# Two buffers of routed rows with their row numbers copied out, in place of four row buffers that the scatters read

**Profile.** How to read it: one execution, slowest core, us unless ns; L and a number is a source line. 1 busy time by engine, 2 the same in 40 slices (tenths; PEclk the granted TensorE clock), 3 DMA queues, 4 the chain that set the end, 5 groups by cost and what they waited for, 6 DMA issues and landing times.

```text
span 366.4 us, 11684 instructions
## 1 busy us (share of the span) xinstructions
PE 252.6 (69%) x4171; PEld 231.7 (63%) x4171; DVE 275.3 (75%) x744; ACT 225.0 (61%) x454; POOL 233.1 (64%) x224
## 2 busy tenths in 40 slices
PE   0069878787889879649867699899898897510000
PEld 0058767776777768548867698899797796510000
DVE  6168986987787688852799979989988989601971
ACT  1126464764565656416884899999899899321750
POOL 0166336287878687756875658858888878872344
PEclk9999998998796988966989899999999999665555
DMA  8723765677674852465772648577687686104996
GB/s 265 170 65 96 205 174 176 182 214 208 195 213 133 232 170 98 142 206 166 244 242 96 202 157 257 152 277 231 191 280 210 212 305 187 33 29 137 232 209 110
DMA packets 66520, 66.89 MB, mean 183 GB/s; under 512 B 7551, under 2 KB 47777, under 8 KB 66464
## 3 DMA queue, kind: packets, MB, share of 16 engines
q1 hardware_dynamic: 58688, 55.54, 50.8%
q0 software_dynamic: 7776, 10.61, 11.4%
HBM read 31.30 MB, written 14.39 MB: 125 GB/s over the span
## 4 chain that ended last, share of the span: by engine, by line
PE 34%; issue 17%; POOL 13%; DVE 11%; DMA 11%; SPq 7%; ACT 6%; POOLq 0%; DVEq 0%; ACTq 0%
POOL expert_outputs L1303 10%; PE ps L475 9%; PE ps L575 5%; DMA ca<-expert_outputs 5%; PE ps L455 4%; PE ps L584 3%; PE ps L493 3%; PE ps L447 2%; PE ps L446 2%; PE ps L508 2%; DMA expert_outputs<-rowb,xt 2%; PE ps L489 1%; SPq L391 1%; DMA xt<-routed_rows 1%; DMA xa<-in_x 1%
## 5 line engine op out<-in xcount | busy, mean ns | idle before, releaser
L575 PE MATMUL ps<-xtT,wst 128*128 128x128 f32 x640 | 83.2, 288 | 9.2 <-ACT turned L713 3.8
L1268 POOL DMA_INDIRECT routed_rows<-rowb,slots x64 | 67.6, 1057 | 34.1 <-issue 27.2
L575 PEld LDWEIGHTS ps<-xtT,wst 128*128 128x128 f32 x640 | 78.9, 202 | 11.7 <-ACT masked L713 5.1
L629 ACT COPY turned<-ps 32x128 f32<-32x128 f32 x128 | 32.8, 256 | 47.3 <-PE ps L447 45.9
L584 PE MATMUL ps<-wdn,hb 128*128 x320 | 41.4, 289 | 10.4 <-DVE hb L1146 9.0
L584 PEld LDWEIGHTS ps<-wdn,hb 128*128 128x128 f32 x320 | 39.2, 203 | 12.5 <-issue 12.5
L475 PE MATMUL ps<-turned 128*128 128x128 f32 x256 | 41.0, 310 | 6.8 <-issue 6.4
L1245 POOL TENSOR_TENSOR rstd<-ve,halfneg 128x8 f32<-128x8 f32 x11 | 18.5, 1681 | 36.8 <-DVE ve L833 22.0
L475 PEld LDWEIGHTS ps<-turned 128*128 128x128 f32 x256 | 35.4, 214 | 8.4 <-issue 6.9
L1303 POOL DMA_INDIRECT expert_outputs<-rowb,xt x24 | 29.2, 1218 | 10.0 <-issue 7.0
L1109 DVE SCALAR_TENSOR_TENSOR ca<-ps,phT 128x512 f32<-128x512 f32 x40 | 27.3, 682 | 10.7 <-PE ps L575 9.5
(11 more groups left out here) (141 smaller groups left out, 619.0 us busy)
## 6 DMA issues: line engine op xcount, KB each, us to landing
wst<-wmf SPq DMA_DIRECT2D x80, 256.0 KB
turned<-in_v_blocks SPq DMA_DIRECT2D x32, 256.0 KB, 3.2
xt<-routed_rows SPq DMA_DIRECT2D x48, 66.0 KB
xa<-in_x SPq DMA_DIRECT2D x8, 256.0 KB, 3.4
masked<-in_ctx SPq DMA_DIRECT2D x16, 128.0 KB, 3.8
cs<-in_ctx SPq DMA_DIRECT2D x32, 64.0 KB, 3.4
masked<-expert_outputs SPq DMA_DIRECT2D x8, 256.0 KB, 3.4
ca<-expert_outputs SPq DMA_DIRECT2D x8, 256.0 KB, 3.7
```

Source lines behind the costliest of these rows:

```text
L575: mm = pe.matmul(ps[:, 2 * q + k, (2 * i + c) * P:(2 * i + c + 1) * P], wst[p][:, w:w + P], xtT[h][:, (2 * q + i) * P:(2 * q + i + 1) * P] ...
L629: ins = act.copy(qT[i][rows, g * P:(g + 1) * P], PQ[rows, :])
L1268: pool.indirect_dma_start(xg, bass.IndirectOffsetOnAxis(ap=slots[R % 2][:, c:c + 1], axis=0), rowbs[R % 2][:, c * ROW:(c + 1) * ROW], None ...
```

**Timings so far.**

| what | before |
|---|---|
| median of 3 runs (lowest to highest) | 368.46 us (366.49 to 374.3) |
| profiled execution: time, span | 368.14 us, 366.4 us |
| PE, VectorE, ScalarE, GpSimd busy | 252.6, 275.3, 225.0, 233.1 us |
| scatters of outputs (L1303), 80 in four groups | 29.2 + 27.8 + 20.2 + 21.3 us busy |
| GpSimd's share of the chain that ended last | 13%, of which L1303 10% |

**Computes.**

```python
def reference(x, ctx, router_w, router_bias, bank_mag, bank_freq, bank_phase, bank_down, norm_w):
    x = x + retention(_layernorm(x), ctx, ctx)     # 16 heads, causal, decaying
    fx = _layernorm(x)
    scores = jnp.einsum('btd,nd->btn', fx, router_w) + router_bias
    topv, topi = jax.lax.top_k(scores, 2)
    weights = jax.nn.softmax(topv, axis=-1)
    mag = jnp.einsum('td,ndh->tnh', fx, bank_mag)
    freq = jnp.einsum('td,ndh->tnh', fx, bank_freq)
    hidden = jnp.tanh(mag) * jnp.cos(jax.nn.softplus(freq) + 0.1 + bank_phase)
    out_all = jnp.einsum('tnh,nhd->tnd', hidden, bank_down)
    out = weighted sum of the two chosen rows of out_all
    out = out * jax.lax.rsqrt(jnp.mean(out * out, axis=-1, keepdims=True) + EPS) * norm_w
    return x + out
```

**Modification.** The row buffers become two. When a group's rows have arrived, GpSimd copies their eight columns of row numbers into one of four small tiles `xid`, and the scatters take their numbers from there. The loads of group T then wait for that copy and for the turning of group T-2, not for scatters. GpSimd's loop is put in order: copy of group T, second half of the scatters of group T-2, first half of those of group T-1; the last two scatters into `routed_rows` follow the first two copies. The four tiles `q1a, q1b, k1, k2` of the first stage, which lay in one of the row buffers, get space of their own.

```diff
-        products = sb("products", TG * ROW)
-        q1a, q1b, k1, k2 = (products[:, 2 * i * P:2 * (i + 1) * P] for i in range(4))
+        q1a, q1b, k1, k2 = (sb(n, 2 * P) for n in ("q1a", "q1b", "k1", "k2"))
...
-        xt = [sb(f"xt{i}", TG * ROW) for i in range(2)] + [products, rowbs[1]]
+        xt = [sb(f"xt{i}", TG * ROW) for i in range(2)]
+        xid = [sb(f"xid{i}", TG, I32) for i in range(4)]
...
-                if T >= len(xt):
-                    wait_apart(sp, *((o, 8 * QUAD * (T - 2 - par)) for o in o_scattered[par]))
+                wait_apart(sp, (s["idx_copied"], T - 1), (s["xt_turned"], 2 * (T - 1)))
...
-                    sp.dma_start(xt[T % 4][:, i * ROW:(i + 1) * ROW], xg[bass.ds(base, P), :]).then_inc(xt_in[T % 4][i // QUAD], 16)
+                    sp.dma_start(xt[par][:, i * ROW:(i + 1) * ROW], xg[bass.ds(base, P), :]).then_inc(xt_in[par][i // QUAD], 16)
...
             def scatter_outputs(T, par, h):
 
-                wait_apart(pool, (xt_in[T % 4][h], 64 * (T // 4) + 64), (s["o_copied"], 2 * T + h + 1))
-                if T == T_EARLY and h == 0:
-                    wait_apart(pool, *((o, 8 * QUAD * (T_EARLY + 1)) for o in o_scattered[1 - T_EARLY % 2]))
+                wait_apart(pool, (s["idx_copied"], T + 1), (s["o_copied"], 2 * T + h + 1))
                 for t in range(QUAD * h, QUAD * h + QUAD):
-                    pool.indirect_dma_start(yg, bass.IndirectOffsetOnAxis(ap=xt[T % 4][:, t * ROW + P:t * ROW + P + 1].bitcast(I32), axis=0),
+                    pool.indirect_dma_start(yg, bass.IndirectOffsetOnAxis(ap=xid[T % 4][:, t:t + 1], axis=0),
                                             ob[par][:, t * P:(t + 1) * P], None,
                                             bounds_check=K * TOK - 1, oob_is_err=False).then_inc(o_scattered[par][h], 16)
 
-            scatter(NG - 2, 0, 8)
-            scatter(NG - 1, 0, 8)
-            for T in range(NTG):
-                for h in range(2):
-                    scatter_outputs(T, T % 2, h)
+            def tiles(T, par):
+                if t_in(T, 0, NTG):
+
+                    wait_apart(pool, *((x, 32 * (T - par) + 64) for x in xt_in[par]), *((o, 8 * QUAD * (T - 2 - par)) for o in o_scattered[par]))
+                    pool.tensor_copy(xid[T % 4][:, :], xt[par][:, :].rearrange("p (t w) -> p t w", w=ROW)[:, :, P].bitcast(I32)
+                                     ).then_inc(s["idx_copied"], 1)
+                if isinstance(T, int) and T < 2:
+                    scatter(NG - 2 + T, 0, 8)
+                if t_in(T, 2, NTG + 2):
+                    scatter_outputs(T - 2, par, 1)
+                if t_in(T, 1, NTG + 1):
+                    if T - 1 == T_EARLY:
+                        wait_apart(pool, *((o, 8 * QUAD * (T_EARLY + 1)) for o in o_scattered[1 - T_EARLY % 2]))
+                    scatter_outputs(T - 1, 1 - par, 0)
+            tiles_loop(pool, tiles)
```

More of the change, by code:

```diff
@@ L230, in build @@
             phase_ready chosen_done phase_turned phT_ready
-            xt_turned xt_copied mf_done abs_done relu_done tanh_done ln_done sin_done
+            idx_copied xt_turned xt_copied mf_done abs_done relu_done tanh_done ln_done sin_done
             theta_sum turns_done theta_done hid_done down_done o_copied
@@ L239, in build @@
         rows_scattered = [sem(f"rows_scattered{i}") for i in range(2)]
-        xt_in = [[sem(f"xt_in{i}{h}") for h in range(2)] for i in range(len(xt))]
+        xt_in = [[sem(f"xt_in{i}{h}") for h in range(2)] for i in range(2)]
         w_staged = [sem(f"w_staged{i}") for i in range(PAIRS)]
@@ L554, in turn_x @@
             def turn_x(T, par, h):
-                pe.wait_ge(xt_in[T % 4][h], 64 * (T // 4) + 64)
+                pe.wait_ge(xt_in[par][h], 32 * (T - par) + 64)
                 wait(pe, s["xt_copied"], 2 * T + h)
@@ L559, in turn_x @@
                     t = QUAD * h + i
-                    mm = pe.transpose(P_XT[:, i * P:(i + 1) * P], xt[T % 4][:, t * ROW:t * ROW + P], identity)
+                    mm = pe.transpose(P_XT[:, i * P:(i + 1) * P], xt[par][:, t * ROW:t * ROW + P], identity)
                 mm.then_inc(s["xt_turned"], 1)
```

**Estimate beforehand.** The prediction took GpSimd's queue of scatters to bound the kernel from group 1's first outputs to group 9's last. Copies +4.2 us, removed idle time -1.3 us: about +3 us, so 371.5 us, range 367 to 377.

**Outcome.** Run time went down by 0.65%.

The kernel after took 365.51 us as a median (362.82 to 371.94), the kernel before 369.97 us (365.80 to 376.03), each over 20 runs. The ratio is 0.9935, 95% interval [0.9906, 0.9965]: 0.65% faster, some 2.4 us, where about 3 us slower was forecast. Ratios leave out slow executions, over 1.5% above the fastest of the same kernel (the second trace of after, further down, is of one), and the medians do not, so these differ by more, 4.5 us. The profiled execution of after took 362.82 us with a span of 361.0 us; it is the shortest of its 20, so its span is not compared with that of before as a whole, but stage by stage.

What follows compares the result with a forecast made beforehand.

Steps and rivals of the forecast that it cites:

- The kernel is bound by GpSimd's queue of scatters: Tile groups 1 to 9: GpSimd issues 72 scatters back to back, 0.30 us apart, and this queue bounds the kernel.
- seven stand in the full queue: 4.2 us: Ten copies added on GpSimd, 0.6 us each: three fall into stretches ending in other waits, seven cost 4.2 us.
- The strongest way to the other side: Copies on GpSimd hide in issue gaps at 0.2 us each; the 1.3 us pays for seven, time stays 368.5 us.
- The gain is the 1.3 us.: GpSimd's idle time before group 7: earlier loads of group 9's rows remove it, saving 1.3 us.
- The run ahead cannot get past GpSimd: With two output buffers, ScalarE still waits for scatters of group T-2, limiting the earlier loads' gain to 1.3 us.

**Why the prediction was wrong.**

**The cause of the outcome.** The kernel got faster because the loads of routed rows no longer wait for GpSimd's scatters of outputs to land. With that wait put back and all else as after, the ratio to before was 0.9996 [0.9950, 1.0041]; with the wait taken away by seven row buffers, and no copies at all, it was 0.9877 [0.9787, 0.9966]; with the whole change 0.9935 [0.9906, 0.9965]. The kernel before, measured again unchanged, had 0.9960 [0.9918, 1.0002]; all four kernels without the wait that gave a ratio lie under it (0.9859 to 0.9940), and the two others with the wait above it (0.9978 and 0.9996). A load of rows stands on the chain that ended last in all four traces with the wait and in none of the five without. In the five traces without the wait, the scatter stage, from the first scatter of group 1 to the end of the last scatter, took 114.25 to 114.47 us, in the four with it 114.23 to 117.98 us. The means of the three traces of before, one of them with shifted addresses, and of the five without the wait are 115.96 and 114.36 us, a difference of 1.6 us. The ratio stands for 2.4 us, with an interval from 1.3 to 3.5 us; whether the rest is more than the difference between executions stays open. The gain does not need the new addresses of the tiles: with those of before, the change had a ratio of 0.9940 [0.9894, 0.9985].

**"The kernel is bound by GpSimd's queue of scatters", and of the copies "seven stand in the full queue: 4.2 us".** This step failed. The prediction took a queue with no gaps but the issue gaps for a full one. Without the wait the copies cost nothing that can be measured: without copies, with ten and with twenty the stage took 114.35, 114.38 and 114.47 us, as the 72 scatters in it became shorter, from 88.64 to 87.20 and 84.57 us in all. What sets the pace once the wait is gone is the loop of ScalarE, VectorE and TensorE, busy for 24.72, 24.61 and 24.39 of 25.55 us in two groups, 12.8 us each; in that stretch ScalarE waited for no scatter, and GpSimd's lag behind its outputs did not grow (4.7 to 4.8 us in groups 4 to 7). GpSimd needs less than 12.8 us: the last 15 scatters after, with VectorE all but idle, took 0.97 us and a gap of 0.30 us each, which makes 8 x 1.27 = 10.2 us a group. Beside VectorE they took up to 1.83 us, and this stretching gives way when a copy is put in. The strongest way to the other side that the prediction named, copies hidden in the issue gaps at the price of the gain, so that the time stays, was nearly the mechanism; but they hide for the most part in the stretched scatters, and the gain beside them was larger than it allowed.

**"The gain is the 1.3 us."** Here the prediction took the idle time of GpSimd ahead of one group, 1.30 us in one execution, for the worth of the earlier loads. The mechanism was right and the size was off. The wait did delay the rows, through them the down product that stands behind their turning on TensorE, and so GpSimd. But the execution that the 1.30 us was read from had a stage as short as those without the wait (114.23 us, against 114.25 and 114.35 in the two traces where group 1 began as late as there), so by this comparison they were worth nothing there. A second trace of the same kernel had 6.4 us ahead of three groups, and its stage was 3.0 us longer.

**"The run ahead cannot get past GpSimd."** With this the prediction held that TensorE and ScalarE, with their rows in time, would still be stopped by GpSimd's queue, since only two output buffers are there. This held in part. Without the wait the last outputs were ready 100.3 us after the first scatter of group 1, against 107.1 us in the second trace of before: 6.8 us earlier. The stage ended 117.21 - 114.38 = 2.8 us earlier. The other 4 us went to GpSimd's queue, which after the last outputs still had 14.1 us of scatters to issue (326.04 + 0.97 - 312.94), against 10.1 us before. So GpSimd sets the end, but not the pace. It was not output buffers that held the run back: ScalarE waited for none of them from 241 to 294 us. The two last copies of ScalarE after, on its timeline, end at 312.94 us:

```profile
310.56 0.59 ACT L736 COPY rowb<-ps 128x512 f32<-128x512 f32 x1 [3.76 <-PE ps L583]
312.35 0.59 ACT L736 COPY rowb<-ps 128x512 f32<-128x512 f32 x1 [1.20 <-PE ps L583]
```

And those of the second trace of before, at 322.97 us:

```profile
320.61 0.58 ACT L737 COPY rowb<-ps 128x512 f32<-128x512 f32 x1 [3.85 <-PE ps L584]
322.39 0.58 ACT L737 COPY rowb<-ps 128x512 f32<-128x512 f32 x1 [1.20 <-PE ps L584]
```

**What to carry to other kernels.**

An engine whose timeline has no gaps is not yet the bottleneck. Look whether its instructions take longer there than where the other engines rest (here up to 1.83 us against 0.97); what is added to it may come out of that stretch, and adding the disputed work twice shows it in one run. A wait whose length depends on when a transfer lands differs from execution to execution, so its cost is read from several traces, not from the idle time of one, and only between traces whose stage began alike (here group 1 began 13.3 or 14.7 us after the first scatter). And a faster loop in front of a queue gives at the end only what the queue has not yet to work off.

**What the runs showed of the hardware.**

A copy of 128x8 numbers on GpSimd took as little as 0.18 us right behind another copy, but 0.56 to 0.58 us where VectorE was in a one-input step on SBUF. VectorE's timeline after, beside the copy at 260.61 to 261.19 us:

```profile
260.30 0.84 DVE L1117 TENSOR_SCALAR turned<-turned 128x1024 int32<-128x1024 int32 x1
```

The copy begins inside this step and ends 0.05 us after it (261.14). The Trainium skill, page "SBUF — State Buffer", section "Who interferes with whom", says that VectorE in a two-port mode, which such a step can enter, and GpSimd exclude each other from a shared pair of ports for a whole instruction; in "SBUF: two separate sides" it says that this also keeps GpSimd from writing the descriptors of its DMAs. The trace agrees: the copy ends with VectorE's step, and scatters are all 0.97 us once VectorE rests. No run here took VectorE's steps away from beside the scatters, so this reason for the stretched scatters is argued, not shown.

What the trace does show is when a stretched scatter ends. In the stage after, 41 of the 72 scatters took more than 1 us, and each of them ends 0.83 to 0.86 us after the end of a VectorE step that reads and writes SBUF alone, never at this distance from the step that reads `ps` (L1108). In 26 of the 41 it is a step with two inputs, so one-input steps in a two-port mode cannot be the whole reason. The scatter that starts at 263.92 us ends at 265.58, 0.86 us after this step (264.72):

```profile
263.50 1.22 DVE L1140 TENSOR_TENSOR ca<-turn,ca 128x1024 f32<-128x1024 f32 x1
```

A copy also started with no issue gap behind a scatter (259.20 + 1.43 = 260.63, the copy at 260.61) and was followed by 0.17 us in place of 0.30, so it replaced part of a gap.
